# The end of the router: table passes ahead of the last up pass, the token list's turn between its halves, down passes counted per bank

### What is the reference?

```python
def _moe_core(x, gate_w, w13, w2):
    logits = jnp.einsum('th,eh->te', x, gate_w)
    scores = jax.nn.softmax(logits, axis=-1)
    topk_w, topk_ids = jax.lax.top_k(scores, K)
    topk_w = topk_w / jnp.sum(topk_w, axis=-1, keepdims=True)
    ...
    buf = jnp.zeros((E, C, x.shape[1])).at[sorted_eid, pos].set(x[tok], mode='drop')
    gu = jnp.einsum('ech,ehf->ecf', buf, w13)
    g, u = jnp.split(gu, 2, axis=-1)
    eo = jnp.einsum('eci,eih->ech', jax.nn.silu(g) * u, w2)
    ...
h = _rmsnorm(hidden_states, norm_w)
x = h.reshape(-1, Hd)
routed = _moe_core(x, gate_w, w13, w2)
shared = jax.nn.silu(x @ shared_gate_w) * (x @ shared_up_w) @ shared_down_w
out = residual + (routed + shared).reshape(B, S, Hd)
```

### What does the change do?

Table passes 14 and 15 run ahead of the last up pass. That pass is cut into its two halves (one per block of 128 columns of the weight); the turn of the token list stands between them, and the row products behind the second. The down pass of block 6 follows behind these products. VectorE does the last middle product after the index casts. The semaphores d_ps and added count single PSUM banks instead of pairs, so that a down pass waits for the add of its own bank alone, and an add for its own bank.

```diff
--- before.py
+++ after.py
@@ -1786,7 +1786,7 @@
             sp.dma_start(r_d[:, D:].rearrange("(t p) e -> p t e", p=P), weights[:]).then_inc(wts_out, 16)
 
             def base(b):
-                sp.wait_ge(added, b + 1)
+                sp.wait_ge(added, CB * b + CB)
                 sp.dma_start(token_rows(y_d[0], b), x[:, CB * b:CB * (b + 1), :]).then_inc(rest_out, 16)
 
             for b in range(5):
@@ -1939,8 +1939,8 @@
                                                 gwt[:, k, :], start=k == 0, stop=k == KD - 1)
                 last.then_inc(l_ps, 1)
 
-            def half(bank, wgt, b):
-                for f in range(KI):
+            def half(bank, wgt, b, blocks=range(KI)):
+                for f in blocks:
                     for k in range(KD):
                         last = nc.tensor.matmul(bank[:, f, :], wgt[:, k, f * P:(f + 1) * P], rt[:, k, S * b:S * (b + 1)],
                                                 start=k == 0, stop=k == KD - 1)
@@ -1958,13 +1958,13 @@
 
             def down(b):
                 pe.wait_ge(av_ready, b + 1)
-                if b:
-                    pe.wait_ge(added, b)
                 for c in range(CB):
+                    if b:
+                        pe.wait_ge(added, CB * (b - 1) + c + 1)
                     for f in range(KI):
                         last = nc.tensor.matmul(dbank[c][:], gated[:, b % 2, f, c * P:(c + 1) * P], sd[:, f, :],
                                                 start=f == 0, stop=f == KI - 1)
-                last.then_inc(d_ps, 1)
+                    last.then_inc(d_ps, 1)
 
             def hot(lo_t, hi_t):
                 for t in range(lo_t, hi_t):
@@ -2029,16 +2029,17 @@
             down(5)
             hot(7, 11)
             gate(7)
-            hot(11, 14)
-            up(7)
-            hot(14, NT)
+            hot(11, NT)
             pe.sem_inc(tab_ps, 1)
-            down(6)
+            pe.wait_ge(av_ready, B - 1)
+            half(ubank, su, B - 1, range(KI // 2))
             pe.wait_ge(token_ready, 1)
             nc.tensor.transpose(turn_bank, token_of[:], ident[:]).then_inc(turn_ps, 1)
+            half(ubank, su, B - 1, range(KI // 2, KI)).then_inc(u_ps, 1)
             pe.wait_ge(turned_ready, 2)
             nc.tensor.matmul(same_bank, token_t[:], own[:], start=True, stop=False)
             nc.tensor.matmul(same_bank, final_row[:], shared[:], start=False, stop=True).then_inc(same_ps, 1)
+            down(6)
             down(7)
 
         @block.vector
@@ -2097,15 +2098,14 @@
                 dve.wait_ge(u_ps, b + 1)
                 dve.wait_ge(sil_ready, b + 1)
                 if b >= 2:
-                    dve.wait_ge(d_ps, b - 1)
+                    dve.wait_ge(d_ps, CB * (b - 1))
                 nc.vector.tensor_tensor(gated[:, b % 2], gsil[:], ubank[:], ALU.mult).then_inc(av_ready, 1)
 
             def residual(b):
-                dve.wait_ge(d_ps, b + 1)
                 for c in range(CB):
+                    dve.wait_ge(d_ps, CB * b + c + 1)
                     xb = x[:, CB * b + c, :]
-                    last = nc.vector.tensor_tensor(xb, xb, dbank[c][:], ALU.add)
-                last.then_inc(added, 1)
+                    nc.vector.tensor_tensor(xb, xb, dbank[c][:], ALU.add).then_inc(added, 1)
 
             for b in range(B):
                 if b:
@@ -2277,7 +2277,6 @@
             steps.then(nc.vector.tensor_scalar(empty[:], tabs[:], 0.0, unit[:], ALU.is_equal, ALU.mult))
             steps.then(nc.vector.tensor_tensor(empty[:], empty[:], final_row[:], ALU.add))
             nc.vector.tensor_tensor(token_of[:], tabs[:], empty[:], ALU.add).then_inc(token_ready, 1)
-            middle(7)
             dve.wait_ge(turn_ps, 1)
             nc.vector.tensor_copy(final_row[:], turn_bank[:, P - 1:P].to_broadcast([P, P])).then_inc(turned_ready, 1)
             nc.vector.tensor_copy(token_t[:], turn_bank).then_inc(turned_ready, 1)
@@ -2285,6 +2284,7 @@
             dve.wait_ge(same_ps, 1)
             for q in range(2):
                 nc.vector.tensor_copy(ix[q][:], same_bank[:, 2 * q:2 * q + 2]).then_inc(ix_ready, 1)
+            middle(7)
             steps.then(nc.vector.tensor_copy(route[:, 1], same_bank))
             residual(6)
             residual(7)
```

### What did one profiled run look like?

The page is one execution under the profiler, slowest core; times in us unless marked ns, Lnnn a source line. Parts: engine busy times, 40 slices in busy tenths (PEclk is TensorE's granted clock), DMA queues, the critical chain, the costliest instruction groups (busy, mean ns, idle before and its releaser), DMA issues. The chain is left out here.

```text
span 1229.0 us, 22324 instructions
## 1 busy us (share of the span) xinstructions
PE 1111.4 (90%) x6283; PEld 834.2 (68%) x6284; DVE 845.9 (69%) x1628; ACT 510.9 (42%) x1067; POOL 403.7 (33%) x323
## 2 busy tenths in 40 slices
PE   6999799878888598999889997999999999999997
PEld 6989666444444357989878674777767776777773
DVE  3548457878877646878886994767677677666656
ACT  1332134166665348888622162333333333333330
POOL 0000000111110110476753001556666556556630
PEclk9999899999999798998988997999999999999999
DMA  7424420010000158656066313878799898887659
GB/s 274 152 90 162 155 102 1 0 18 1 0 0 1 52 195 285 247 211 233 1 217 223 61 52 118 227 175 232 174 239 245 194 234 219 188 188 190 141 95 377
DMA packets 98716, 183.29 MB, mean 149 GB/s; under 512 B 13513, under 2 KB 31305, under 8 KB 98672
## 3 DMA queue, kind: packets, MB, share of 16 engines
q1 hardware_dynamic: 81040, 144.41, 34.9%
q0 software_dynamic: 17632, 38.32, 15.8%
HBM read 136.56 MB, written 50.34 MB: 152 GB/s over the span
## 5 line engine op out<-in xcount | busy, mean ns | idle before, releaser
L2373 POOL DMA_INDIRECT y_d<-tail,x_ox x78 | 167.5, 2148 | 133.9 <-ACT tail L2600 106.5
L2445 PE MATMUL x_h<-x_w_hi,x_t_hi 128*128 x320 | 127.9, 400 | 3.1 <-DVE x_t_lo L2614 3.1
L1662 POOL DMA_INDIRECT e_rows<-r_d,x_ix x80 | 85.3, 1066 | 129.7 <-issue 113.6
L2446 PE MATMUL x_h<-x_w_lo,x_t_hi 128*128 x320 | 127.7, 399 | 0.0
L2447 PE MATMUL x_h<-x_w_hi,x_t_lo 128*128 x320 | 127.6, 399 | 0.0
L2614 DVE TENSOR_TENSOR x_w_lo<-w,x_w_hi (+1 forms) x64 | 109.6, 1752 | 2.6 <-ACT x_w_hi L2571 2.6
L2562 ACT ACTIVATE e_rows<-x_h 128x256 f32<-128x256 f32 x80 | 30.8, 385 | 184.2 <-PE x_h L2447 175.3
L211 POOL TENSOR_TENSOR ln_rstd<-ln_ve,powers 128x2 f32<-128x2 f32 (+1 forms) x40 | 26.3, 657 | 244.7 <-DVE ln_ve L205 244.7
L2614 DVE TENSOR_TENSOR x_t_lo<-x_xb,x_t_hi 128x512 fp32r<-128x512 f32 x80 | 55.2, 692 | 42.3 <-ACT x_t_hi L2557 39.0
L1542 DVE SCALAR_TENSOR_TENSOR h_c<-h_qk,h_d 128x768 f32<-128x768 f32 x64 | 58.2, 951 | 22.9 <-PE h_qk L1436 9.6
L2445 PEld LDWEIGHTS x_h<-x_w_hi,x_t_hi 128*128 128x128 f32 x320 | 60.9, 190 | 18.2 <-issue 3.3
(11 more groups left out here) (436 smaller groups left out, 2688.7 us busy)
## 6 DMA issues: line engine op xcount, KB each, us to landing
w<-in_L_ffn_w SPq DMA_DIRECT2D x32, 1024.0 KB
w<-in_L_ffn_w SPq DMA_DIRECT2D x32, 512.0 KB
h_negm<-negm_d SPq DMA_DIRECT2D x15, 1024.0 KB, 6.9
raw<-in_L_ffn_w SPq DMA_DIRECT2D x3, 2816.0 KB, 16.0
x_res<-in_x SPq DMA_DIRECT2D x8, 512.0 KB, 4.6
ctx_in<-in_ctx SPq DMA_DIRECT2D x8, 512.0 KB, 3.4
kt_d<-ct SPq DMA_DIRECT2D x8, 512.0 KB, 3.1
vc_d<-ctx_in SPq DMA_DIRECT2D x8, 512.0 KB, 2.6
```

The lines of the kernel that those rows point to most:

```text
L1662: nc.gpsimd.indirect_dma_start(out=xg[q][s], out_offset=None, in_=r_d, in_offset=bass.IndirectOffsetOnAxis(ap=ix[q][:, s:s + 1], axis=0), ...
L2373: nc.gpsimd.indirect_dma_start(out=y_d[s], out_offset=bass.IndirectOffsetOnAxis(ap=ox[q][:, s:s + 1], axis=0), in_=eo[q][s][:], in_offset= ...
L2445: nc.tensor.matmul(hbank[s], hi[:, k, :], w13p[0][:, at, k, :], start=k == 0, stop=False)
L2446: nc.tensor.matmul(hbank[s], hi[:, k, :], w13p[1][:, at, k, :], start=False, stop=False)
```

### What were the times without the change?

| | |
|---|---|
| median of 3 runs | 1231.31 us (1231.14 to 1234.65) |
| profiled execution, its own time | 1230.78 us |
| its span, 1 core | 1229.0 us |
| mean granted TensorE clock | 0.962 |
| PE busy | 1111.4 us, 90% of the span |
| DVE busy | 845.9 us, 69% |
| ACT busy | 510.9 us, 42% |
| POOL busy | 403.7 us, 33% |

### What did the forecast say?

It took the PE and DVE chain to the router's last residual add as the bound: products done 746.3, down passes 753.5, add 754.2 against 757.1, so 1231.3 - 2.9 = 1228.4 us, range 1226.6 to 1230.9.

### Faster or slower?

The edit hardly moved the run time (-0.32%).

| | before | changed |
|---|---|---|
| median | 1232.38 us (20 runs, 1227.3 to 1236.86) | 1228.68 us (20 runs, 1224.88 to 1232.74) |
| ratio, with its 95% interval | | 0.9968, 0.9956 to 0.998 |
| profiled execution, its own time and span | 1230.78, 1229.0 us | 1232.2, 1230.2 us |

The changed kernel is faster: 3.7 us between the medians, 0.32% by the ratio (0.20 to 0.44%). The execution that was profiled for it is one of its slowest, longer than the profiled one of before, so whole spans must not be compared; distances inside the router's end can be.

A forecast was written before the change was run, and what follows sets the result against it.

The forecast's parts named there:

- a chain of TensorE and VectorE to the last residual add: Last 20 us of the router block: the residual add, ending at 757.1 us before, would end at 754.2, 2.9 sooner.
- The last residual add ends the block, and the gathers don't end last: Router block's end: the add sets the experts' start; gathers move ahead with the index casts and finish before it.
- Half clock until 743.3: Last up pass: with PE idler ahead, the half-clock stretch ending inside 740 to 741 us lasts perhaps to 743.3.
- 3.5 and 1.9: Last up pass: its first half takes about 3.5 us, ending near 743.3, and its second half 1.9 us.
- priced only for the last down pass: Router's end: counts per bank let two down passes run without a wait, 3.6 us each at full clock, until 753.5.
- The shift reaches the end whole: From the router block's end to the kernel's end: a shift there arrives undiminished, since everything behind starts from it; -2.9 us.

The follow-up runs named there:

- the second trace: The kernel before run once more with no edit, for a second trace of it; ratio 0.9991 (0.9969 to 1.0013), 1232.4 us.

### Why was the prediction right, and which of its steps weren't?

The forecast was 1228.4 us, 2.9 less than before, all of it won at the router's end, by a chain of TensorE and VectorE to the last residual add. Measured were 1228.68 us and a ratio of 0.9968 (0.9956 to 0.998) over 20 runs of each, 3.7 us less. The direction and the size held. That the size held is in part luck: less was won at the router's end than forecast, and in the traces as much again was won ahead of it, where the forecast expected nothing. The forecast gave 0.65 to a change within 0.3% and 0.28 to a larger gain; the 0.32% measured (0.20 to 0.44%) takes in that line.

**The main cause.** The new order is worth most of it, for it lets the gathers start 4.3 us sooner; the counts per bank add a little, and mostly move the gain to another place. By place, two gains of about 2 us each add up in the traces. The first lies at the end of the router's block. Putting the last two table passes ahead of the last up pass, and the token list's turn between its halves, brings GpSimd's four gathers forward: their first instruction starts 15.02 us behind the last gate pass instead of 19.35. GpSimd drains behind the gathers before any engine enters the experts' block. The experts' first cast starts at 25.75 and 26.10 in two traces of the changed kernel, against 27.85 and 27.77 in two of the kernel before: 1.7 to 2.1 us sooner. The second lies ahead of the last gate pass and comes of the counts per bank. The down pass of block 3 used to wait 2.13 us for the adds of both banks and then ran in 5.37 us at a mean granted clock of 0.68; now it waits 1.53 for one bank, and runs in 3.67 at 1.00. From block 4's gate pass to the last one it takes 39.2 us in all five traces with counts per bank, and 41.2 in all three without. Together, from block 4's gate pass to the cast: 69.08 and 69.00 us before, 64.95 and 65.28 changed, so 3.7 to 4.1 sooner. By edit, the new order with the old counts took 66.00, 3.0 to 3.1 less, all of it at the end of the block, and timed at 0.9975 (0.9956 to 0.9995) of before, 3.1 us. The counts on top of it win 0.7 to 1.1 in the traces, 2.0 ahead of the last gate pass less 1.0 to 1.3 given back at the end, and the timed runs don't resolve that. The counts in the old order took 67.53, 1.5 less, but timed at 1.0011 (0.9992 to 1.0031).

**"The last residual add ends the block, and the gathers don't end last": wrong.** The forecast followed the chain over TensorE and VectorE to the last add and took the gathers for done by then. In the kernel before two chains tied: SyncE issued the last store of x behind the last add and was done at 757.8, and GpSimd's drain ended at 757.9. In the second trace both ended at 762.3. In all eight traces the cast starts 0.4 to 0.5 us behind the later of these two. To end the block sooner both had to move. With the counts per bank alone the last add came 4.6 us sooner behind the last gate pass and the cast 0.5 us later; in the changed kernel the add ends 5.35 us sooner and the cast waits 4.47 us for GpSimd. Over eight traces the drain ends 0.4 to 0.6 us behind the last packet of the gathers.

**"Half clock until 743.3": wrong.** The forecast let TensorE's half clock last longer because TensorE would be idler ahead of the up pass. The changed kernel was granted 1.00 from 738 to 755 us; halves of the up pass took 1.89 us each, not 3.5 and 1.9, and both down passes 7.03 together. For the last add that made 5.35 us of the forecast 2.9. It didn't help: that chain won 2.4 us more than the forecast said, and the gathers, which now end the block, won only 1.7 to 2.1.

**The counts per bank, priced only for the last down pass.** The forecast used them to take the wait from the last down pass, which held: 7.03 us for both, without a wait. It put what they do to the down passes ahead at nothing, and there they were worth 2.0 us. At the end of the block they cost: with the old counts and the new order the cast came at 24.78, with the counts at 25.75 and 26.10.

**What the forecast left out: the stores.** Sooner and separate adds release the two 512 KB stores of x sooner, and they now run among the gathers' packets (it is the counts per bank that release them so early: with the old counts the last one was issued behind the gathers' last packet). The drain behind the last gather grows from 2.8 and 2.7 us to 5.0 and 5.35. With both stores issued in the next block it was 3.1, and the cast came at 23.76; with the second pair of gathers moved there it came at 23.42, 1.1 us behind the last add, and the kernel took 1224.4 us, 0.9938 (0.9918 to 0.9959) of before. The Trainium skill, "DMA: Bandwidth & Descriptors", section "Queues, rings and completion order", says that each DMA engine takes turns between the queues for which it has work, packet by packet. The trace agrees in that both queues were served at once: from 755 to 759.7 us 162 packets of gathers and 439 of stores ran side by side, where before, from 755 to 757.9 us, 177 packets of gathers ran alone. Whose turn came when, it doesn't show.

**"The shift reaches the end whole": held within the spread.** From the first cast to the end of the span there were 470.7 and 470.0 us before (1229.0 less 758.31, 1232.7 less 762.75) and 470.0 and 469.5 changed.

**What stays open.** The 3.7 to 4.1 us of the traces fit both timings of the changed kernel (2.5 to 5.4 us by the 20 runs; 0.9 to 5.5 by the second, 0.9974, 0.9955 to 0.9993). They don't fit the counts alone, where the traces show 1.5 us won and the runs at most 1.0, and no trace shows why. Block 4's gate pass itself started anywhere from 687.8 to 695.2 us over eight traces, too wide to tell whether the change does anything ahead of it. Why the clock fell in the order of before is open as well: with the counts per bank alone, in that order, the up pass ran at full clock, and with the second gathers moved, in the new order, its first half took 2.78 us. The order of the passes alone doesn't decide it.

### What carries over to other kernels?

Where a block ends with all engines meeting, list what each engine's end waits for, the drain behind its last DMA instructions too: the engine that looks idle may be the one that all wait for, and a tie of a tenth of a microsecond in the profile hides it. Where two chains tie, shortening one wins nothing: bringing forward the work that gates the gathers paid here, while shortening the chain beside it released stores that slowed the gathers. Before distances are counted from a place in the trace, check that no edit acts ahead of it: here half of the gain lay there, in a semaphore that all eight blocks share. Transfers that the next block doesn't need at once are better issued on its side of the boundary.

### What did the runs show of the hardware?

- GpSimd's drain at this block's end lasted until its indirect DMAs had moved their rows: it ended 0.4 to 0.6 us behind their last packet in eight traces, and took 2.7 to 5.35 us from the last gather instruction's end, with the longest times where both stores of x ran in between (5.0 to 5.35).
- A stretch in which PE was busy for 3.06 of 6 us (738 to 744) kept the granted clock at 1.00, whereas the kernel before was granted 0.57 from 737 to 741 after 1.13 busy us of 3 (734 to 737), and 0.60 from 741 to 745 in its second trace.
- A down pass before which PE stood idle for 2.13 us ran at a mean granted clock of 0.68, in all three traces with the old counts; behind 1.53 us of idleness it ran at 1.00 and took 3.67 us instead of 5.37, in all five with the new ones.
- Executions of one kernel differed by 4.5 us at the last gate pass (730.46 and 734.98 in two traces of the kernel before), more than the effect that was sought; distances from that pass to the last add repeated within 0.01 us in two traces each of the kernel before and of the changed one.
